# Attention with the query scale inside a masked minimum over negated scores, and a cosine product that reads PSUM

### What is the reference?

```python
q = _rmsnorm(q, q_norm_w); k = _rmsnorm(k, k_norm_w)      # t * rsqrt(mean(t*t) + 1e-6) * w
q = _rope(q, pos);         k = _rope(k, pos)
scores = einsum('bqhd,bkhd->bhqk', q, k_all) / sqrt(128)
scores = where(valid, scores, -1e30)
probs  = softmax(scores)
o      = einsum('bhqk,bkhd->bqhd', probs, v_all)
return einsum('bse,de->bsd', o.reshape(...), Wo)
```

### What was edited?

The query half of the norm weights is multiplied by -1 while the tables are built, so the scores come out negated, and the mask constant becomes +1e30. The reduction multiplies the negated scores by the row's factor r_q (a pointer to a 128x1 column in place of the constant 1.0), adds the mask, stores that, and takes the minimum. That minimum is the bias of the exponential as it stands, whose scale is now -1.0. GpSimd writes r_q, with the factor 1/sqrt(128) folded into its mean, where VectorE made r_q and its negative before. The cosine product reads the query projection from its PSUM bank and not from the copy q_raw, and the projection of keys and values, which overwrites that bank, waits for it. The sine product on GpSimd still reads q_raw. A new wait keeps a reduction from overwriting top[h] before the exponential of the step before has read it.

```diff
...
 CHUNK = GW // SEQS
 LW = CT * (DM + P)
 SCALE = 1.0 / float(np.sqrt(P))
-MASKED = -1e30
+MASKED = 1e30
 
 
 TWO_PI_1 = 6.28125
...
 
         dve.wait_ge(self.trig, 2)
         link(dve.tensor_scalar(self.turns[:, :, :], self.sin[:, :, :], -1.0, None, ALU.mult))
+        link(dve.tensor_scalar(self.normw[:, 0:P], self.normw[:, 0:P], -1.0, None, ALU.mult))
         for j in range(4):
             if j >= 2:
                 dve.wait_ge(self.tab_stored[j % 2], 16 * (j // 2))
...
         ssq_q, ssq_k = sb("ssq_q", [P, QPK]), sb("ssq_k", [P, 1])
         rms_q, rms_k = sb("rms_q", [P, QPK]), sb("rms_k", [P, 1])
         minus_half = sb("minus_half", [P, QPK])
-        r_q, neg_r_q = pair("r_q", [P, QPK]), pair("neg_r_q", [P, QPK])
+        r_q = pair("r_q", [P, QPK])
         qt_hi, qt_lo = sb("qt_hi", [P, QPK * P], F32R), sb("qt_lo", [P, QPK * P], F32R)
         kt_hi, kt_lo = sb("kt_hi", [P, KEYS], F32R), sb("kt_lo", [P, KEYS], F32R)
         v_hi, v_lo = pair("v_hi", [P, KT + 1, P], F32R), pair("v_lo", [P, KT + 1, P], F32R)
-        top, neg_top = sb("top", [P, QPK]), sb("neg_top", [P, QPK])
+        top = sb("top", [P, QPK])
         den, inv = sb("den", [P, QPK]), sb("inv", [P, QPK])
         pt_hi, pt_lo = pair("pt_hi", [P, DM], F32R), pair("pt_lo", [P, DM], F32R)
         ot_hi, ot_lo = sb("ot_hi", [P, DM], F32R), sb("ot_lo", [P, DM], F32R)
...
                     pool.tensor_tensor(k_b[:, :], kv[n.parity][:, KT, 0:P], rope[n.parity][:, 3 * P:4 * P], ALU.mult).then_inc(k_sin, 1)
 
                     pool.wait_ge(q_squared, n.times(1, 1))
-                    if not n.first:
-                        pool.wait_ge(q_scaled, n.times(1))
                     held(pool, pool_held)
-                    pool.tensor_scalar(rms_q[:, :], ssq_q[:, :], 1.0 / P, 1e-6, ALU.mult, ALU.add).then_inc(q_mean, 1)
+                    pool.tensor_scalar(rms_q[:, :], ssq_q[:, :], 1.0 / (P * SCALE * SCALE), 1e-6 / (SCALE * SCALE), ALU.mult, ALU.add).then_inc(q_mean, 1)
                     pool.wait_ge(q_mean, n.times(1, 1))
-                    pool.tensor_tensor(rms_q[:, :], rms_q[:, :], minus_half[:, :], ALU.pow).then_inc(q_rms, 1)
+                    if i.off >= 1 or not isinstance(i.trip, int):
+                        pool.wait_ge(maxed, i.times(4))
+                    pool.tensor_tensor(r_q[n.parity][:, :], rms_q[:, :], minus_half[:, :], ALU.pow).then_inc(q_rms, 1)
                 if more:
                     gather(m, range(KT - 2, KT) if cur else range(KT))
 
...
                 act.activation(out, ps[:, bank, 0:width], ACT.Copy).then_inc(hi_done, 1)
 
             def softmax_exp(i, h):
-                act.wait_ge(biased, i.times(4, h + 1))
-                act.activation(prob[:, i.parity, h, :], prob[:, i.parity, h, :], ACT.Exp, bias=neg_top[:, h:h + 1],
-                               scale=r_q[i.parity][:, h:h + 1], accum_out=den[:, h:h + 1]).then_inc(expd, 1)
+                act.wait_ge(maxed, i.times(4, h + 1))
+                act.activation(prob[:, i.parity, h, :], prob[:, i.parity, h, :], ACT.Exp, bias=top[:, h:h + 1],
+                               scale=-1.0, accum_out=den[:, h:h + 1]).then_inc(expd, 1)
 
             def body(i, prev, cur, nxt):
                 n = i.plus(1)
...
                     act.wait_ge(q_done, n.times(1, 1))
                     if not n.first:
                         act.wait_ge(q_sin, n.times(1))
-                        act.wait_ge(q_cos, n.times(1))
                         act.wait_ge(q_squared, n.times(1))
                     act.activation(q_raw[:, :], ps[:, BANK_P, :], ACT.Copy).then_inc(q_copied, 1)
                 if prev:
...
                 bank = BANK_T + j % 2
                 dve.tensor_tensor(out, ps[:, bank, 0:width], hi_part.bitcast(F32), ALU.subtract).then_inc(lo_done, 1)
 
-            def masked_max(i, h):
+            def scaled_masked_min(i, h):
                 p = i.parity
                 if h == 0:
                     dve.wait_ge(mask_in[p], i.half(1) * 16)
-                    dve.wait_ge(q_scaled, i.times(1, 1))
+                    dve.wait_ge(q_rms, i.times(1, 1))
+                if not i.first:
+                    dve.wait_ge(expd, i.times(4, h - 3))
                 dve.wait_ge(s_done, i.times(4, h + 1))
                 held(dve, dve_held)
                 dve.tensor_tensor_reduce(prob[:, p, h, :].rearrange("p (a k) -> p a k", a=2),
                                          ps[:, BANK_S + 2 * (h % 2):BANK_S + 2 * (h % 2) + 2, 0:KEYS // 2],
-                                         mask[p][:, :].rearrange("p (a k) -> p a k", a=2), 1.0, -3.0e38, ALU.add, ALU.max,
+                                         mask[p][:, :].rearrange("p (a k) -> p a k", a=2), r_q[p][:, h:h + 1], 3.0e38, ALU.add, ALU.min,
                                          top[:, h:h + 1]).then_inc(maxed, 1)
-                dve.wait_ge(maxed, i.times(4, h + 1))
-                if not i.first:
-                    dve.wait_ge(expd, i.times(4, h - 3))
-                dve.tensor_tensor(neg_top[:, h:h + 1], top[:, h:h + 1], neg_r_q[p][:, h:h + 1], ALU.mult).then_inc(biased, 1)
 
             def invert(i, h):
                 dve.wait_ge(expd, i.times(4, h + 1))
...
                 if prev:
                     lo(i, 1, pt_lo[1][:, :], DM, pt_hi[1][:, :])
                 if cur:
-                    masked_max(i, 0)
+                    scaled_masked_min(i, 0)
                     normalise(i, 0)
                 if nxt:
                     dve.wait_ge(q_copied, n.times(1, 1))
...
                     if not n.first:
                         dve.wait_ge(turned, turn_no(i.plus(-1), QUERIES) + 1)
                     cosine = rope[n.parity][:, 0:P].unsqueeze(1).broadcast_to([P, QPK, P])
-                    dve.tensor_tensor(q_a[:, :].rearrange("p (h d) -> p h d", h=QPK), q_raw[:, :].rearrange("p (h d) -> p h d", h=QPK),
+                    dve.tensor_tensor(q_a[:, :].rearrange("p (h d) -> p h d", h=QPK), ps[:, BANK_P, :].rearrange("p (h d) -> p h d", h=QPK),
                                       cosine, ALU.mult).then_inc(q_cos, 1)
                 if prev:
                     lo(i, 2, pt_lo[0][:, :], DM, pt_hi[0][:, :])
                 if cur:
-                    masked_max(i, 1)
-                    masked_max(i, 2)
+                    scaled_masked_min(i, 1)
+                    scaled_masked_min(i, 2)
                 if prev:
                     lo(i, 3, pt_lo[1][:, :], DM, pt_hi[1][:, :])
                 if cur:
                     invert(i, 1)
                 if cur:
-                    masked_max(i, 3)
+                    scaled_masked_min(i, 3)
                 if prev:
                     lo(i, 4, pt_lo[0][:, :], DM, pt_hi[0][:, :])
                 if cur:
...
                         dve.wait_ge(summed, i.times(1, -1))
                     here = att[:, ds(i.plus(-1).times(1) % SEQS, 1), :].rearrange("p a n -> p (a n)")
                     dve.tensor_tensor(here, ps[:, BANK_P, :], here, ALU.add).then_inc(summed, 1)
-                if nxt:
-
-                    dve.wait_ge(q_rms, n.times(1, 1))
-                    if i.off >= 1 or not isinstance(i.trip, int):
-                        dve.wait_ge(expd, n.times(4, -4))
-                    dve.tensor_scalar(r_q[n.parity][:, :], rms_q[:, :], SCALE, None, ALU.mult)
-                    dve.tensor_scalar(neg_r_q[n.parity][:, :], rms_q[:, :], -SCALE, None, ALU.mult).then_inc(q_scaled, 1)
 
             run(dve, body)
 
...
                     if not cur:
                         pe.wait_ge(first_lo_done, 5)
                     pe.wait_ge(q_copied, n.times(1, 1))
+                    pe.wait_ge(q_cos, n.times(1, 1))
                     project(n, qkv_base, QW, 2 * P, ps[:, BANK_P, 0:2 * P], kv_done)
                 if prev:
                     values(i, 3)
```

More of the change, by code:

```diff
@@ L718, in attention @@
             sem(n) for n in ("q_copied", "kv_copied", "q_squared", "k_squared", "expd", "normed_1", "hi_done", "kc_hi_done", "kn_hi_done", "v_hi_done", "w_hi_done", "o_hi_done"))
-        lo_done, kc_lo_done, kn_lo_done, maxed, biased, inverted, normed, q_scaled, q_cos, k_cos, k_roped, o_lo_done, summed, cleared = (
-            sem(n) for n in ("lo_done", "kc_lo_done", "kn_lo_done", "maxed", "biased", "inverted", "normed", "q_scaled", "q_cos", "k_cos",
+        lo_done, kc_lo_done, kn_lo_done, maxed, inverted, normed, q_cos, k_cos, k_roped, o_lo_done, summed, cleared = (
+            sem(n) for n in ("lo_done", "kc_lo_done", "kn_lo_done", "maxed", "inverted", "normed", "q_cos", "k_cos",
                              "k_roped", "o_lo_done", "summed", "cleared"))
```

### Where does the old version spend its time?

How to read it: one execution, slowest core, us unless ns; L and a number is a source line. 1 busy time by engine, 2 the same in 40 slices (tenths; PEclk the granted TensorE clock), 3 DMA queues, 4 the chain that set the end, 5 groups by cost and what they waited for, 6 DMA issues and landing times. The chain is left out here.

```text
span 1402.1 us, 28460 instructions
## 1 busy us (share of the span) xinstructions
PE 1310.0 (93%) x7280; PEld 1074.7 (77%) x7280; DVE 1134.7 (81%) x2469; ACT 847.9 (60%) x2123; POOL 846.5 (60%) x982
## 2 busy tenths in 40 slices
PE   5976999999999999999999999999999999999969
PEld 4765878778887877788787878878777777878747
DVE  6455888888888888888888888888888887889754
ACT  5224666676666667666666766666666666666610
POOL 3307666666666666667666666666666666666220
PEclk9997999999999999999999999999999999999989
DMA  7244333322333333233333323333332333332041
GB/s 280 97 136 134 109 112 112 103 96 90 108 108 112 112 103 99 88 107 108 112 112 103 98 89 107 108 112 112 103 102 87 109 105 112 112 103 76 6 124 61
DMA packets 77268, 149.61 MB, mean 107 GB/s; under 512 B 10816, under 2 KB 31680, under 8 KB 76992
## 3 DMA queue, kind: packets, MB, share of 16 engines
q1 hardware_dynamic: 64960, 115.80, 25.5%
q0 software_dynamic: 12288, 33.57, 7.5%
HBM read 138.32 MB, written 11.01 MB: 107 GB/s over the span
## 5 line engine op out<-in xcount | busy, mean ns | idle before, releaser
L891 ACT ACTIVATE prob<-prob,neg_top,r_q 128x640 f32<-128x640 f32 x256 | 235.7, 921 | 327.8 <-DVE neg_top L990 326.4
L801 POOL DMA_INDIRECT kv<-in_kv,rows x256 | 264.0, 1031 | 107.3 <-issue 54.5
L974 DVE TENSOR_TENSOR pt_lo<-ps,pt_hi 128x512 fp32r<-128x512 f32 x320 | 218.7, 683 | 31.8 <-ACT pt_hi L887 31.5
L983 DVE CUSTOM_DVE_ANT_0 prob<-ps,mask 128x640 f32<-128x640 f32 x256 | 207.6, 811 | 7.3 <-PE ps L288 2.9
L1101 PE MATMUL ps<-cst,prob 128*128 128x128 f32 x1280 | 195.6, 275 | 2.7 <-DVE prob L1003 2.2
L887 ACT ACTIVATE pt_hi<-ps 128x512 fp32r<-128x512 f32 x320 | 188.7, 590 | 12.1 <-PE ps L1101 11.4
L286 PE MATMUL ps<-w_hi,xs 128*128 (+1 forms) x512 | 181.2, 354 | 13.9 <-DVE w_lo L966 12.0
L1101 PEld LDWEIGHTS ps<-cst,prob 128*128 128x128 f32 x1280 | 154.5, 140 | 45.4 <-DVE prob L1003 11.4
L286 PE MATMUL ps<-kt_hi,qt_hi 128*128 128x320 f32 x512 | 181.5, 354 | 4.1 <-DVE top L983 3.3
L287 PE MATMUL ps<-w_lo,xs 128*128 (+1 forms) x512 | 175.0, 342 | 0.0
L288 PE MATMUL ps<-w_hi,xs 128*128 (+1 forms) x512 | 174.8, 341 | 0.0
(11 more groups left out here) (241 smaller groups left out, 3073.8 us busy)
## 6 DMA issues: line engine op xcount, KB each, us to landing
xs<-x_split SPq DMA_DIRECT2D x64, 512.0 KB, 3.3
mask<-mask_tab SPq DMA_DIRECT2D x64, 320.0 KB, 3.9
w_raw<-in_att_w SPq DMA_DIRECT2D x63, 320.0 KB, 2.9
rope<-rope_tab SPq DMA_DIRECT2D x64, 256.0 KB, 3.6
kv<-in_kv,rows POOLq DMA_INDIRECT x256, 3.0
prob<-in_att_w SPq DMA_DIRECT2D x1, 2560.0 KB, 12.9
mask_tab<-mask_part SPq DMA_DIRECT2D x8, 320.0 KB, 2.2
x<-in_x SPq DMA_DIRECT2D x2, 1024.0 KB, 8.2
```

What stands on the lines that cost most here:

```text
L801: pool.indirect_dma_start(kv[p][:, j, :], None, t["kv"], bass.IndirectOffsetOnAxis(ap=rows[p][:, j:j + 1], axis=0)).then_inc(kv_in[p], 16)
L891: act.activation(prob[:, i.parity, h, :], prob[:, i.parity, h, :], ACT.Exp, bias=neg_top[:, h:h + 1], scale=r_q[i.parity][:, h:h + 1], acc ...
L974: dve.tensor_tensor(out, ps[:, bank, 0:width], hi_part.bitcast(F32), ALU.subtract).then_inc(lo_done, 1)
L983: dve.tensor_tensor_reduce(prob[:, p, h, :].rearrange("p (a k) -> p a k", a=2), ps[:, BANK_S + 2 * (h % 2):BANK_S + 2 * (h % 2) + 2, 0:KEY ...
```

### How fast was the old version?

| what | value |
|---|---|
| time, median of 3 runs | 1406.28 us (1402.99 to 1407.71) |
| the profiled execution: span | 1402.1 us |
| TensorE matmul (PE) busy | 1310.0 us, 93% |
| VectorE (DVE) busy | 1134.7 us, 81% |
| ScalarE (ACT) busy | 847.9 us, 60% |
| GpSimd (POOL) busy | 846.5 us, 60% |
| mean granted TensorE clock | 0.985 |

### Did it help?

Change in run time: -7.1%.

The changed kernel takes 1306.22 us (median of 4 runs, 1305.91 to 1307.89) against 1406.99 us for the kernel before (median of 4 runs, one more than in the table above); the ratio is 0.929, 95% interval 0.9273 to 0.9306. That is 101 us. The forecast was 1362 us, a gain of 45, with a range of 1343 to 1384. The profiled execution of the changed kernel spans 1303.8 us at the same mean granted TensorE clock, 0.985.

What follows compares the result with a forecast made beforehand. The prediction took TensorE to set the pace, with waits for VectorE's low parts holding about 51 us. Nine tenths of that, about 45 us, off 1406.28 gave 1362 us, with a range of 1343 to 1384 us.

Steps and rivals of the forecast that it cites:

- What bounds the kernel: In the 64 attention steps TensorE sets the pace, but waits 118 times for the probabilities' low part from VectorE.
- The direction: Whole kernel: faster by over 0.3% with chance 0.92, within 0.3% 0.04, slower by over 0.3% 0.04.
- nothing new lands on TensorE's path: TensorE's order: the key projection comes microseconds after the cosine product, so the change adds nothing to its path.
- The price of the waits: TensorE's 118 waits for low parts: 34.9 us in the table, scaled by 0.50 over 0.34 to about 51 us.
- the sum: Whole kernel: nine tenths of the 51 us of TensorE's waits, about 45 us, off 1406.28.
- The cosine product: On VectorE, ahead of the late subtraction: 1740 ns falls to about 0.68 us, giving back about 68 us; that wait should vanish.
- The small product: On VectorE, four 128x1 products a step go, 158.6 us in all, mean 620 ns; one ended with GpSimd's subtraction.
- The rival: VectorE's 256 reductions: a pointer factor costs over 1 us more each, giving about 1420 us; slower by over 0.3%: 0.04.

### Why was the prediction wrong, with the right mechanism?

The main cause of the measured gain of 101 us: before the change, VectorE's 128x1 product between the maximum of a row and its exponential had two tensor operands in SBUF. For the first head it began within 0.12 us of GpSimd's weight subtraction in 58 of the 64 steps and ended under 0.03 us after it, so that it lasted about 1.6 us for 0.16 us of work. It was held. Everything of the step hangs behind it: the exponential, the copy of the queries behind that in ScalarE's order, the cosine product, and VectorE's whole following block of reductions and subtractions. With that one product of the first head written as a tensor-scalar operation, and nothing else changed, the kernel took 1327.24 us against 1406.85, which is 80 us. With all four so written and the cosine product read from PSUM, and no arithmetic removed, it took 1306.79 us, all of the gain (the changed kernel took 1306.22).

- **What bounds the kernel** was said rightly: TensorE, with waits for VectorE's low parts. The waits fell from 118 to one.
- **The direction, and the claim that nothing new lands on TensorE's path,** were right. The key projection's new wait for the cosine product shows up once in the trace, at 1.6 us.
- **The price of the waits was the first step that failed.** The forecast took the 34.9 us that the table of waits prints, scaled it by one example (0.50 us late over 0.34 printed) to 51 us, and took nine tenths of it, 45 us, as the gain. By the starts of the matmuls, the third value product of a step shrank from 1.24 to 0.70 us, and the fourth and fifth together from 1.95 to 1.40. These are 1.09 us, or 70 us in 64 steps, and not 51. On average a matmul that waits starts 0.46 us late, and the one behind it another 0.11 us late, which the forecast did not count; 118 times 0.57 is 67 us.
- **The losses that no wait for a low part names were the second: the sum put them at nothing.** The stretches around them shrank by 0.47 us a step more, 30 us in all: scores and transpose behind the third value product 0.08, transposes of keys and first probabilities 0.23, and scores of the first head up to the projection 0.16. With the cosine product alone changed, only the first of these moved; with the small product alone changed, they moved by 0.07, 0.14 and 0.11. The table of waits hardly shows them, because the bars of the matmuls overlap, but the starts do. Before the change the query projection started 0.24 us after VectorE's addition to the output in all 56 middle steps, so it waited for the addition, which frees its bank. In the same 56 steps the transposes of the first probabilities started 0.06 us after VectorE's last normalisation, and the output product 0.25 us after ScalarE had written the high part of its factor. In the changed kernel the first of these distances is left in 2 steps and the other two in none.
- **The cosine product was rightly sized and wrongly weighed.** It fell from 1740 to 685 ns, 68 us of VectorE, and the forecast put the late low part for the third value product, which stands right behind it in VectorE's order, down to it. With the cosine product alone read from PSUM the kernel gained 38 us, with one of the two waits of a step removed. But with only the small products rewritten, the same wait went while the cosine product still took 1.8 us: the long operation brings no such wait when it starts 1.4 us earlier. Reading it from PSUM on top of that gave another 12 us (1318.86 to 1306.79), so it was not free either.
- **The small product was counted as time on VectorE** (158.6 us over 256), and the forecast even noted the one that ended with GpSimd's subtraction, but it was spread over four heads. What counted was one head's 1.6 us at the top of a serial chain. The two causes overlap, so their gains don't add: 38 and 87 us alone, 99 together.
- **The rival,** a reduction with a pointer factor that takes over 1 us more, did not come: it went from 811 to 880 ns. The exponential, with a constant scale in place of a pointer, fell from 921 to 823 ns. The kernel with both operations rewritten and no arithmetic removed has neither and the same time, so neither decided anything here.

That GpSimd is the holder rests on the records of before: 129 of the 256 small products took over 0.24 us, and all of them overlap a two-tensor operation of GpSimd and end 0.01 to 0.03 us after the end of one. The 60 short ones that began while one ran did so in its last 0.2 us, and so had little left to wait for. In the tensor-scalar form 188 overlap and none of the 256 took over 0.22 us. GpSimd's own operations were not moved in any run.

The Trainium skill, page "SBUF — State Buffer", section "Who interferes with whom", states that a VectorE instruction with two SBUF inputs contends with a GpSimd instruction that reads SBUF, while one with at most one SBUF input, outside the two-port modes, does not, and that "Issue order, not op shape, decides who blocks." By that rule the small and the cosine products can be held and the cosine product from PSUM can't, nor can the tensor-scalar form if its pointer is not counted as an input; the traces agree: 1.6 against 0.21 us, and 1740 against 685 ns. On the order they agree in part. With the minimum kept and the cosine product put back to SBUF, the start decided between cosine and sine product: VectorE was held in the 19 steps in which it started 0.02 us or more behind GpSimd, and GpSimd in the 43 others that began together. But the small product was held even where the profile shows it to start first, in 44 of the first heads before the change, mostly by up to 0.12 us; why is not shown.

### What carries over to other kernels?

When a tiny VectorE operation has a mean far above its shortest time, look in the timeline for the GpSimd operation that ends with it, and first change its form (one operand as a pointer scalar, or in PSUM) before removing it: two operations rewritten gave here what the whole change gave. Price such a hold by what hangs behind it in the order of all engines, not by its own busy time. And size TensorE's losses by the distance of matmul starts, stretch by stretch, and look for starts that follow the end of another engine's operation at a fixed distance, since the table of waits showed 35 of 101 us here.

### What did the hardware show beside this?

- A 128x1 operation can last 1.6 us: it stood until GpSimd's 1.57 us subtraction had ended. The held cosine product of 512 columns ended 0.55 us after GpSimd's sine product; unheld it takes 0.69 us in all.
- The hold goes both ways. With the cosine product back in SBUF in the changed kernel, GpSimd's sine product took about 1.8 us for 1.3 in the 43 steps in which VectorE had begun first or under 0.02 us behind.
- The tensor-scalar form is not free of holds in every size. With the four unused products added to the changed kernel, the 128x640 normalisation took up to 1.66 us for 0.55 when GpSimd's sine product began within 0.02 us of it, while the 128x1 form was never held. In the kernel before, none of the 192 normalisations was longer than 0.69 us; 59 met the sine product, and all of these had begun at least 0.32 us ahead of it.
- The reduction takes 69 ns more with its factor as a pointer and a minimum in place of the maximum (880 for 811), and the exponential 98 ns less with its scale as a constant (823 for 921), bias as a pointer in both.
